# The last key's values of a second cross attention as a block diagonal: four wide products behind the narrow ones

## The diff under test

The last key's values are laid out as a block diagonal: a DRAM tensor `vd_dram` of 32 x 4 x 512 holds, for each batch, four rows; row `hl` has the 32 features of the heads with that `hl` and zeros elsewhere. It is made once, at b = 1: zeros are stored, then four DMAs write the diagonal parts out of `VL`, each step waited for by SP. `vrow` then takes four rows of 512 on four partitions for each batch. With it, the last key of four heads is one product with 4 rows and 128 columns of weights: four of them in a batch, behind all narrow products, in place of sixteen. The last key's column is transposed for the four `hl` at once, and ScalarE copies 4 x 128 in place of 1 x 512. The narrow products of the four `hb` now follow one another with nothing between; the first of all opens the bank.

```diff
+        vd_zeroed = sem("vd_zeroed")
+        vd_in = sem("vd_in")
...
                 if b == 1:
                     sp.wait_ge(act_drained, J.drain["vl",][1])
                     sp.wait_ge(ready, J.ready["t5", T - 1])
+                    sp.wait_ge(zero_made, 1)
+                    sp.dma_start(vd_dram.rearrange("b l d -> (b l) d"), Z).then_inc(vd_zeroed, 16)
+                    sp.wait_ge(vd_zeroed, 16)
+                    for hl in range(HG):
+                        sp.dma_start(vd_dram[:, hl, :].rearrange("b (h l d) -> b h l d", l=HG, d=DK)[:, :, hl, :],
+                                     VL[0:BATCH, :].rearrange("b (h l d) -> b h l d", l=HG, d=DK)[:, :, hl, :]).then_inc(vd_in, 16)
+                    sp.wait_ge(vd_in, 16 * HG)
                 if b >= 1:
                     v = b - 1
                     if v >= NVR:
                         sp.wait_ge(ready, J.ready["o4", v - NVR])
-                    sp.dma_start(vrow[0:1, v % NVR, :], VL[v:v + 1, :]).then_inc(vrow_in[v % NVR], 16)
-                if b == NC4:
-                    sp.wait_ge(zero_made, 1)
+                    sp.dma_start(vrow[0:HG, v % NVR, :], vd_dram[v]).then_inc(vrow_in[v % NVR], 16)
...
                     bk = banks(("l4", v))
-                    for hl in range(HG):
-                        mm = nc.tensor.transpose(bk[0:1, hl * P:(hl + 1) * P], S4[v % 2][:, hl, KT * P:KEYS], ident)
-                    mm.then_inc(ready, 1)
+                    nc.tensor.transpose(bk[0:HG, 0:P], S4[v % 2][:, :, KT * P], ident).then_inc(ready, 1)
...
                     for hb in range(C):
-                        for k in range(KT + 1):
+                        for k in range(KT):
                             for hl in range(HG):
...
-                                if k < KT:
-                                    nc.tensor.matmul(out_, Vb[v % 2][:, k, hs], PT4[v % 2][:, k, ps], start=(k == 0), stop=False)
-                                else:
-                                    mm = nc.tensor.matmul(out_, vrow[0:1, v % NVR, hs], pl4[0:1, v % 2, ps], start=False, stop=True)
+                                nc.tensor.matmul(out_, Vb[v % 2][:, k, hs], PT4[v % 2][:, k, ps], start=(k == 0 and hb == 0), stop=False,
+                                                 skip_group_check=True)
+                    for hb in range(C):
+                        mm = nc.tensor.matmul(bk[:, hb * SEQ:(hb + 1) * SEQ], vrow[0:HG, v % NVR, hb * P:(hb + 1) * P],
+                                              pl4[0:HG, v % 2, hb * SEQ:(hb + 1) * SEQ], start=False, stop=True, skip_group_check=True)
                     mm.then_inc(ready, 1)
...
-                    nc.scalar.copy(pl4[0:1, v % 2, :], banks(("l4", v))[0:1, :]).then_inc(act_drained, 1)
+                    nc.scalar.copy(pl4[0:HG, v % 2, 0:P], banks(("l4", v))[0:HG, 0:P]).then_inc(act_drained, 1)
```

More of the change, by code:

```diff
@@ L331, in plan, with build @@
     return J
-def build(nc, x, ctx, ctx_t, ctx_last, mask, units, vecs, rows, scalars, small, small2, jbd, con, dis, meta, xs_dram, yt_dram, meta_dram, out):
+def build(nc, x, ctx, ctx_t, ctx_last, mask, units, vecs, rows, scalars, small, small2, jbd, con, dis, meta, xs_dram, yt_dram, meta_dram, vd_dram, out):
     J = plan()
@@ L2339 @@
     args = [nc.dram_tensor(k, v.shape, mybir.dt.from_np(v.dtype), kind="ExternalInput").ap() for k, v in arrays.items()]
-    for name, shape, dt in (("xs_dram", (NT, P, D), F32), ("yt_dram", (TOP * TOK + NT * P, D), F32), ("meta_dram", (P, NT * 2), U32)):
+    for name, shape, dt in (("xs_dram", (NT, P, D), F32), ("yt_dram", (TOP * TOK + NT * P, D), F32), ("meta_dram", (P, NT * 2), U32), ("vd_dram", (BATCH, HG, D), F32)):
         args.append(nc.dram_tensor(name, shape, dt, kind="Internal").ap())
```

## What the kernel has to compute

```python
# q: 32 tokens a batch; k, v: 257 context rows a batch; 16 heads of 32 features
scores = jnp.einsum('bhsd,bhtd->bhst', q, k) * inv_sqrt_dk
scores = jnp.where(mask, scores, jnp.float32(-1000000000.0))
weights = jax.nn.softmax(scores, axis=-1)
out = jnp.einsum('bhst,bhtd->bhsd', weights, v)
out = out.transpose(0, 2, 1, 3).reshape(b, s, d)
return out @ wo_w.T + wo_b
```

## The kernel as it stood

| | |
|---|---|
| median of three runs | 1789.21 us |
| the profiled execution | 1792.57 us |
| its span, first to last instruction | 1789.6 us |
| TensorE (matmul) busy | 1646.7 us, 92% |
| VectorE, ScalarE busy | 944.2 us (53%), 646.1 us (36%) |
| mean granted TensorE clock | 0.952 |
| first transposes (L1135) to last product of the stage (L1168) | 864 to 1342 us |

### One profiled run, no edit

How to read it: one execution, slowest core, us unless ns; L and a number is a source line. 1 busy time by engine, 2 the same in 40 slices (tenths; PEclk the granted TensorE clock), 3 DMA queues, 4 the chain that set the end, 5 groups by cost and what they waited for, 6 DMA issues and landing times.

```text
span 1789.6 us, 37879 instructions
## 1 busy us (share of the span) xinstructions
PE 1646.7 (92%) x16852; PEld 1329.1 (74%) x16852; DVE 944.2 (53%) x1376; ACT 646.1 (36%) x1139; POOL 190.8 (11%) x168
## 2 busy tenths in 40 slices
PE   4988888999899899998999999999989998899996
PEld 3733776888677688876888888888867777677885
DVE  4331764433526665472555555555555156558886
ACT  2211145222433411113333333333342511338882
POOL 1200330000100000012000000000003000064331
PEclk9989878999899999999999999999989979999998
DMA  5198100111010011102111111111120200069995
GB/s 210 60 348 324 43 24 24 60 58 58 19 56 3 26 48 56 59 27 76 39 55 55 55 53 48 51 49 37 37 70 9 75 4 4 25 223 377 410 405 195
DMA packets 60673, 172.57 MB, mean 96 GB/s; under 512 B 7280, under 2 KB 24192, under 8 KB 50016
## 3 DMA queue, kind: packets, MB, share of 16 engines
q1 hardware_dynamic: 53536, 153.86, 23.9%
q0 software_dynamic: 3664, 10.27, 1.5%
q10 hardware_dynamic: 3312, 6.03, 0.9%
HBM read 151.68 MB, written 18.39 MB: 95 GB/s over the span
## 4 chain that ended last, share of the span: by engine, by line
PE 80%; DVE 10%; issue 5%; ACT 3%; POOL 1%; DMA 1%; SPq 0%; ACTq 0%; DVEq 0%; POOLq 0%
PE PS L790 22%; PE PS L791 21%; PE PS L792 21%; PE PS L1166 2%; PE PS L897 2%; PE PS L1135 2%; PE PS L1021 2%; PE PS L918 1%; PE PS L1168 1%; DVE bns L1706 1%; PE PS L1150 1%; PE PS L1263 1%; DVE Wl L1771 1%; PE PS L1035 1%; PE PS L805 1%
## 5 line engine op out<-in xcount | busy, mean ns | idle before, releaser
L790 PE MATMUL PS<-T1h,Wh 128*128 128x512 f32 x512 | 209.2, 409 | 23.6 <-DVE T1l L1784 11.7
L791 PE MATMUL PS<-T1l,Wh 128*128 128x512 f32 x512 | 206.6, 404 | 0.0
L792 PE MATMUL PS<-T1h,Wl 128*128 128x512 f32 x512 | 206.3, 403 | 0.0
L1637 POOL TENSOR_TENSOR rs<-ve,half 128x1 f32<-128x1 f32 (+1 forms) x64 | 46.8, 731 | 1389.8 <-DVE ve L1721 1058.6
L1771 DVE TENSOR_TENSOR Wl<-W,Wh 128x2048 fp32r<-128x2048 f32 x45 | 103.1, 2291 | 96.1 <-ACT Wh L1312 96.1
L790 PE MATMUL PS<-CTh,Wh 128*128 128x256 f32 x512 | 148.3, 290 | 0.6 <-ACT SCP L1510 0.6
L791 PE MATMUL PS<-CTl,Wh 128*128 128x256 f32 x512 | 144.8, 283 | 0.0
L792 PE MATMUL PS<-CTh,Wl 128*128 128x256 f32 x512 | 144.8, 283 | 0.0
L790 PEld LDWEIGHTS PS<-T1h,Wh 128*128 128x128 f32 x512 | 100.8, 197 | 46.8 <-DVE T1l L1784 12.8
L790 PE MATMUL PS<-Wh,B1h 128*128 128x512 f32 x336 | 132.9, 396 | 0.0
L2127 DVE COPY pool_area<-PS 128x512 f32<-128x512 f32 x64 | 44.3, 692 | 165.6 <-PE PS L792 165.6
(11 more groups left out here) (334 smaller groups left out, 3462.4 us busy)
## 6 DMA issues: line engine op xcount, KB each, us to landing
W<-units_dram SPq DMA_DIRECT2D x54, 1024.0 KB, 5.9
pool_area<-units_dram SPq DMA_DIRECT2D x19, 1024.0 KB, 8.2
pool_area<-ctx_t_dram SPq DMA_DIRECT2D x32, 512.0 KB, 4.0
T1f<-ctx_dram SPq DMA_DIRECT2D x25, 512.0 KB, 6.8
SCP<-units_dram SPq DMA_DIRECT2D x9, 1024.0 KB, 8.5
H<-ctx_t_dram SPq DMA_DIRECT2D x15, 516.0 KB, 8.0
T1f<-ctx_t_dram SPq DMA_DIRECT2D x12, 516.0 KB, 7.5
xs_dram<-pool_area SPq DMA_DIRECT2D x23, 256.0 KB, 2.4
```

What stands on the lines that cost most here:

```text
L790: nc.tensor.matmul(out_, a[0], b[0], start=first, stop=False)
L791: nc.tensor.matmul(out_, a[0], b[1], start=False, stop=False)
L792: return nc.tensor.matmul(out_, a[1], b[0], start=False, stop=last)
L1637: nc.gpsimd.tensor_tensor(rs[:, t, 0:n], ve[:, t, 0:n], half[:, 0:n], ALU.pow).then_inc(power_ready, 1)
```

## Timing with the edit

The kernel now needs 0.67% less time.

The median of seven runs is 1776.77 us (1769.77 to 1783.58) against 1789.21 of seven runs of the kernel before: a ratio of 0.9933, with a 95% interval of 0.9915 to 0.9951. The change makes the kernel faster, by 12.4 us. The forecast was 28.2 us and a range that ended at 1772: the direction held, the size did not, and the measured time lies outside the range. The profiled execution took 1774.85 us (span 1773.1).

The account below looks back on a forecast made before the run. TensorE (PE) was taken to bound the kernel. Transposes 10.2 us and product 17.7 us, with 0.3 us for the last copy, made 28.2 us, taking the median from 1789.21 to 1761.0; range 1752 to 1772 with the dear and cheap cases.

Parts of the forecast that it names:

- What bounds the kernel: Second cross attention: TensorE (PE) busy throughout at full clock, so a microsecond taken from it in a batch is one less.
- the setup's cost of 0: DMAs at b = 1: zeros, short pieces and the delayed loads all land before their readers need them; cost 0.
- Part 1, transposes: Last key's transposes: one in place of four, at 0.109 us each, gains 0.33 us a batch.
- Part 2, the product: Product of attention and values: 1.27 us against 1.84 through fewer shape changes and wide passes, gain 0.57 us a batch.
- 64 narrow passes in one go: First term of the new product: 0.134 + 48 x 0.008 = 0.52 us.
- The change of shape: Pause without a start between narrow and wide passes in the product, 0.126 us, once a batch.
- Wide passes, from the first start to the last: Eight passes of the last key's four products: 0.08 + 6 x 0.065 = 0.47 us, step priced from L1106.
- The way out to the dense product: Change back from wide passes to the next dense product: 0.15 us, as 0.12 and 0.03 for a longer pass.
- The rival with dear wide passes: Wide passes in the product cost 0.109 us each: gain 0.59 us a batch, 1770.6 us; chance 0.12.
- the serial rival: Wide passes on the same four rows can't overlap load and product: 0.36 us a step, 1836 us; chance 0.03.
- The rival that the order's gaps don't come from the change of shape: The product's 0.12 us gaps are tied to the work, so it gains 0: 1779 us; chance 0.03.
- The clock: Lower-clock stretch behind the last batch may shrink or grow: 3 us expected either way, 8 at most, 1758 to 1764.

Follow-up runs that it names:

- the order alone: Kernel before with only the order changed, all narrow products of a batch first, then the sixteen one-row products: 1764.44 us against 1787.92, ratio 0.9855.
- the version with 128 rows: Changed kernel with last-key products cut to 32 columns and given all 128 rows, the added probability rows zero: 1755.87 us, ratio 0.9811 to the kernel before.
- the two versions with 32 columns, in turn and at the end: Changed kernel, wide products cut to 4 x 32: right behind each block's narrow ones, 1779.22 us (one run); behind all narrow ones, 1760.79 us, ratio 0.9842.

## Looking back

### Why the prediction was wrong

**What bounds the kernel** was right. PE set the pace before and after, the period fell by what PE was spared, and no wait on another engine appeared. The softmax stayed covered, and the setup's cost of 0 held: the short DMAs landed in 1.5 to 1.9 us where 2.0 to 4.8 were allowed for.

**Part 1, transposes**: 0.33 us a batch forecast. The version that undoes the order but keeps the single transpose has a period of 14.93 against 15.25: 0.32. Right, and with it the reading of L1140, that the moving columns and not the weights set a full transpose's 0.109 us.

**Part 2, the product**, is the step that failed: 0.57 us forecast, 0.13 measured. The price of a wide pass makes 0.33 of the 0.44 us that are missing. The terms:
- 64 narrow passes in one go: 0.52 forecast, 0.58 measured. The first sixteen take 0.15, as the 0.35 us of the first round in the earlier trace rows say, not the 0.134 of a later round, and over the long run a step is about 9 ns, not the 8 read from eight steps.
- The change of shape, 0.126: as forecast.
- Wide passes, from the first start to the last: 0.47 forecast, 0.80 measured. This is the term that was mis-sized: a step was taken as 0.065 us and is 0.112. It came from L1106, because weights and moving operand had the same sizes. But L1106 is a transpose, and a product with the very same operands takes 0.112. I had argued that L1140 assigns the 0.109 of a full transpose to its 128 moving columns. That was right for transposes, and I used it to exclude a step of 0.109 for products, which it can't do: in a product the load takes as long by itself.
- The way out to the dense product: 0.15 forecast, 0.20 measured.

The rival with dear wide passes, given a chance of 0.12, has the right step but not the right sum: it kept the other terms, gave 0.59 us a batch and 1770.6 us, where 0.43 were gained. The two small misses, 0.06 + 0.05 us, make up most of that difference. So the range, closed at 1772, was too narrow even for a case that it named. Two slips in the other bounds changed nothing: with a step of 8 ns the gain is 0.57 + 0.47 - 0.06 = 0.98, not 0.96, and the serial rival counts eight steps of 0.36 us against seven of the forecast; with seven it comes to some 1825 us.

The section "LDWEIGHTS (loading the stationary operand)" of the page "TensorE: Matmul & The Clock Gate" in the Trainium skill was the argument against my price, and the runs side with it: its 128 / 1.2 = 107 ns for any number of rows stands beside 112 ns, measured with 4 rows and with 32. I set it aside on the strength of the transposes, which follow one another in 0.065 us and which this section does not set apart. The rule behind the slower rival (a load overlaps matmuls in flight only when its row group differs, in the section "The mechanism", which also lets a load run ahead into the background weight buffer) is not what happens here: wide passes on the same four rows, with a load of 0.187 us and a product of 0.271 follow one another in 0.112.

**The rival that the order's gaps don't come from the change of shape** is excluded by the order alone (0.75 us less in the product) and by the version with 128 rows. **The clock**: the profiled span fell by 16.5 us where the stage gave 13.3; 2.7 of the rest lie ahead of the stage, whose first transposes start at 861.3 instead of 864.1. These can't be put down to the change: in the two versions with 32 columns, in turn and at the end, which share all code ahead of the stage, the first transposes start at 857.7 and 866.1. The mean granted clock ahead of them was 0.96 and 0.94 there, and 0.95 and 0.94 in the kernels after and before; that the clock alone moves the start was not tested. The stretch at the lower clock around the last batch is 17.1 us long before and after and comes 16.8 us earlier. It begins ahead of the last batch's transposes; the 0.83 of the earlier trace rows is the mean of a window that holds only its end. By windows, before and after:

```profile
1331.60:1348.70 17.10, 10.86 (x121) 8.44 (x122) 5.28 (x7) 5.61 (x12) 0.00 (x0) 0.50 0.30 111
...
1314.80:1331.90 17.10, 9.83 (x92) 8.20 (x93) 5.97 (x8) 5.30 (x12) 0.00 (x0) 0.50 0.34 130
```

### What to carry to other kernels

Price a small product by its weights' columns, from rows of the same operation: an f32 product with 128 columns cost 0.112 us a pass whether 32 or 64 columns moved through it, while the same work as products of 32 columns side by side cost some 0.035 for the four passes in place of one. Count the changes of shape in a sequence of small products first: each cost some 0.12 us here, as much as a dozen narrow passes, and sorting them by shape gave more (0.73 us a batch) than the merged transpose (0.32), while merging the products lost 0.62. When a change bundles a new order with a new form, try the order alone.

### What was not expected of the hardware

- An f32 transpose with 32 x 128 weights and 32 moving columns repeats every 0.065 us, an f32 product with the same operands every 0.112 us for each of its two passes, so 0.22 us for the product. Why the transpose's load is faster is left open; it was not tried with other shapes.
- Narrow products of 128 x 32 cost about 9 ns a pass in a long run, with live data in all rows or with zeros in 124 of the 128; filling rows with zeros to keep the shape saved 0.12 us a batch (14.20 to 14.08).
- On leaving the wide shape for the next product, 0.20 us pass from the last start, against 0.12 from a 32-column shape and 0.15 from a 64-column one.
